# A shared MLP in fp32 on turned tiles that were kept, with the marks and the weight splits put at other steps

## The diff under test

The shared blocks no longer use split operands: one fp32 matmul for "up" from the turned tile that the logits used (all 8 are now kept in `xT`), and one for "down" from `hid`. Their turned copies, their splits of tile, hidden values and weights, and the second gelu into `hid_hi` are gone; the shared weights have a tile of their own, `w_shared`. The shared "down" follows its "up" by 3 steps in place of 4. In the routing stage no step stands beside the logits any more; three steps stand between the logits and the sum for the places. Marks begin at step 8 in place of 4, three units to two steps in place of one to one, and the list is finished at step 20 in place of 21. Weight splits of experts 0 and 1 come before the routing, those of 2 to 7 at steps 4, 6, ... 14; before, they came at steps 6, 9, ... 27. The statistics of a tile are taken two tiles ahead in place of three. To make room, temporary tiles of the routing lie in `gate_b` and `wz`.

```diff
-        ws = sb("ws", [P, 2, 2, HC * P], F32R)
+        w_shared = sb("w_shared", [P, 2, HC * P])
...
-        xT_all = sb("xT", [P, 2, TW])
+        xT_all = sb("xT", [P, TILES, TW])
...
-        LAG = HC
+        SHARED = TILES * HC
+        LAG, SHARED_LAG = HC, HC - 1
...
-        FIRST_MARKS = HC
-        ROWS_AT = FIRST_MARKS + UNITS + 1
-
-        def step_beside(i, first):
-
-            n = i - (4 if first else 1)
-            return n if 0 <= n < HC else None
+        FIRST_MARKS = 2 * HC
+        ROWS_AT = FIRST_MARKS + 2 * (UNITS - 1) // 3 + 2
+
+        def units_at(n):
+
+            return [u for u in range(UNITS) if FIRST_MARKS + 2 * u // 3 == n]
+
+        def weights_at(n):
+
+            return n // 2 if n % 2 == 0 and 2 <= n // 2 < EXPERTS else None
...
+        def down_at(n):
+
+            m = n - SHARED_LAG
+            return m if 0 <= m < SHARED else n - LAG if SHARED + LAG <= n < STEPS + LAG else None
...
+                if j < 0:
+                    nc.tensor.matmul(out[:], w_shared[:, 0, c * P:(c + 1) * P], xT_all[:, k], start=True, stop=True).then_inc(s["up_done"], 1)
+                    return
...
+                if j < 0:
+                    pe.wait_ge(*s.at("gelu_done", n + 1))
+                    nc.tensor.matmul(out[:], w_shared[:, 1, c * P:(c + 1) * P], hid[:, n % HC], start=(c == 0), stop=(c == HC - 1))\
+                        .then_inc(s["down_done"], 1)
+                    return
...
             turn_for_route(0)
-            take(0)
             for i in range(TILES):
                 if i + 1 < TILES:
                     turn_for_route(i + 1)
                 find_logits(i)
-                if step_beside(i, first) is not None:
-                    step(step_beside(i, first))
+            for n in range(HC - 1):
+                step(n)
             find_places()
+            step(HC - 1)
             for n in range(HC, STEPS + TAIL):
                 step(n)
-                if 0 <= n - FIRST_MARKS - 1 < UNITS:
-                    add_marks(n - FIRST_MARKS - 1)
+                for u in units_at(n - 1):
+                    add_marks(u)
...
-                if not hi_by_dve(n):
+                if n >= SHARED and not hi_by_dve(n):
                     nc.scalar.activation(hid_hi[:, n % RING], bank[up_bank(n)][:], ACT.Gelu_apprx_tanh, bias=bias)
...
-                pool.wait_ge(*s.at("taken", TILES + j - 2))
+                if j >= XIN:
+                    pool.wait_ge(*s.at("taken", j - XIN + 1))
+
+                pool.wait_ge(*s.at("up_done", HC * (TILES + j - 3) + 2))
...
             if first:
                 v.tensor_copy(before_r[:], before[:])
                 v.tensor_copy(every_r[:], every[:])
                 v.tensor_copy(column_no16[:], column_no[:])
+                split_weights(0)
+                split_weights(1)
             route()
-            for n in range(HC - 1):
-                step(n)
             if first:
                 dve.wait_ge(const_ready, CONSTS)
             find_spots()
-            step(HC - 1)
             for n in range(HC, STEPS + TAIL):
                 if n == ROWS_AT:
                     keep_rows()
                 step(n)
-                if first and n % 3 == 0 and n // 3 - 1 <= EXPERTS:
-                    split_weights(n // 3 - 1)
-                if 0 <= n - FIRST_MARKS < UNITS:
-                    mark(n - FIRST_MARKS)
+                if first and weights_at(n) is not None:
+                    split_weights(weights_at(n))
+                for u in units_at(n):
+                    mark(u)
...
-            for m in range(2, MLPS):
-                load_raw(m)
-                store_parts(m - 2)
+            for e in range(2, EXPERTS):
+                load_raw(e)
+                store_parts(e - 2)
+            store_parts(EXPERTS - 2)
             store_parts(EXPERTS - 1)
```

More of the change, by code:

```diff
@@ L207, in macaron_kernel @@
         top, top_at = (sb(k, [P, TOP, BLOCKS]) for k in ("top", "top_at"))
-        equal, ranked, rest = (sb(k, [P, BLOCKS, EXPERTS]) for k in ("equal", "ranked", "rest"))
+        for_while = [a.rearrange("p (n e) -> p n e", e=EXPERTS) for w in (gate_b[:].rearrange("p k n -> p (k n)"), wz[:].rearrange("p h n -> p (h n)"))
+                     for a in (w[:, q * BLOCKS * EXPERTS:(q + 1) * BLOCKS * EXPERTS] for q in range(4))]
+        equal, ranked, rest = for_while[0], for_while[1], for_while[4]
+        at_place = gate_b[:, 1].rearrange("p (k n e) -> p k n e", k=TOP, e=EXPERTS)
         lead = sb("lead", [P, BLOCKS])
@@ L213, in macaron_kernel @@
         picks_r = sb("picks_r", [P, BLOCKS * EXPERTS], F32R)
-        newly, upto, base = (sb(k, [P, EXPERTS, BLOCKS]) for k in ("newly", "upto", "base"))
+        newly, upto, base = (a.rearrange("p n e -> p (n e)").rearrange("p (e n) -> p e n", e=EXPERTS) for a in for_while[5:])
         place = sb("place", [P, BLOCKS, EXPERTS])
-        at_place = sb("at_place", [P, TOP, BLOCKS, EXPERTS])
         spot_f, spot_n, spot_hi, spot_lo = (sb(k, [P, TOP * BLOCKS]) for k in ("spot_f", "spot_n", "spot_hi", "spot_lo"))
@@ L239, in macaron_kernel @@
         b_dn_of = sb("b_dn_of", [P, LISTED])
+        shared_in = sem("shared_in")
         raw_in = [sem(f"raw_in_{n}") for n in range(2)]
@@ L257, in macaron_kernel @@
             marks_in=UNITS, rows_ready=1, xn_stored=16 * TILES,
-            table_ready=2, taken=NBLK, x_hi_ready=NBLK, x_lo_ready=NBLK, up_done=STEPS, gelu_done=STEPS, lo_done=STEPS,
+            table_ready=2, taken=LISTED, x_hi_ready=LISTED, x_lo_ready=LISTED, up_done=STEPS, gelu_done=STEPS, lo_done=STEPS - SHARED,
             down_done=STEPS, evicted=NBLK, back_in=NBLK, finished=NBLK, combined=TILES)
@@ L286, in halves, with w_up, w_dn @@
             return src.rearrange("p (h n) -> p h n", h=2)
[L288 to L294, removed]
+        def w_up(j, low, c):
+            return wr[:, j % WRING, 0, low, c * P:(c + 1) * P]
+        def w_dn(j, low, c):
+            return wr[:, j % WRING, 1, low, c * P:(c + 1) * P]
+        def down_at(n):
+            m = n - SHARED_LAG
+            return m if 0 <= m < SHARED else n - LAG if SHARED + LAG <= n < STEPS + LAG else None
         def hi_by_dve(n):
-            return n >= TILES * HC and n % HC == 1
+            return n >= SHARED and n % HC == 1
         def moe_pe(pe, s, first):
@@ L310, in find_logits @@
                     n = i * TB + b
-                    ins = nc.tensor.matmul(bank[2][:, n * EXPERTS:(n + 1) * EXPERTS], blk(xT_all[:, i % 2], b), wroute, start=True, stop=True)
+                    ins = nc.tensor.matmul(bank[2][:, n * EXPERTS:(n + 1) * EXPERTS], blk(xT_all[:, i], b), wroute, start=True, stop=True)
                 ins.then_inc(s["logits_in"], 1)
@@ L326, in add_marks, with take @@
                 ins.then_inc(s["marks_in"], 1)
[L328 to L336, removed]
+            def take(j):
+                pe.wait_ge(*s.at("xin_in", 16 * TB * (j // XIN + 1), j % XIN))
+                if j > 0:
+                    pe.wait_ge(*s.at("x_lo_ready", j))
+                turn(pe, bank[7], lambda b: xin[:, j % XIN, b]).then_inc(s["taken"], 1)
@@ L338, in up @@
             def up(n):
                 k, c, out = n // HC, n % HC, bank[up_bank(n)]
[L340 to L345, removed]
+                j = k - TILES
+                if n == 0 and first:
+                    pe.wait_ge(shared_in, 16)
@@ L346, in up @@
+                if j >= 0 and c == 0:
+                    pe.wait_ge(*s.at("x_lo_ready", j + 1))
+                    pe.wait_ge(*s.at("up_in", 16 * (j // WRING + 1), j % WRING))
                 if ups_before(n) > 0:
                     pe.wait_ge(*s.at("gelu_done", ups_before(n)))
-                nc.tensor.matmul(out[:], w_up(k, 0, c), xh[:, k % 2], start=True, stop=False)
-                nc.tensor.matmul(out[:], w_up(k, 1, c), xh[:, k % 2], start=False, stop=False)
-                nc.tensor.matmul(out[:], w_up(k, 0, c), xl[:, k % 2], start=False, stop=True).then_inc(s["up_done"], 1)
+                if j < 0:
+                    nc.tensor.matmul(out[:], w_shared[:, 0, c * P:(c + 1) * P], xT_all[:, k], start=True, stop=True).then_inc(s["up_done"], 1)
+                    return
@@ L352, in down @@
+                nc.tensor.matmul(out[:], w_up(j, 0, c), xh[:, j % 2], start=True, stop=False)
+                nc.tensor.matmul(out[:], w_up(j, 1, c), xh[:, j % 2], start=False, stop=False)
+                nc.tensor.matmul(out[:], w_up(j, 0, c), xl[:, j % 2], start=False, stop=True).then_inc(s["up_done"], 1)
             def down(n):
                 k, c, q, out = n // HC, n % HC, n % RING, bank[3 + n // HC % 2]
-                if c == 0:
[L355 to L362, removed]
+                j = k - TILES
+                if c == 0 and k >= 2:
+                    pe.wait_ge(*s.at("evicted", k - 1))
@@ new lines, in down @@
+                if j < 0:
[3 more added lines that the diff above has]
+                    return
+                if c == 0:
```

(110 more changed lines are left out.)

## What the kernel has to compute

```python
def _moe_forward(x, Wfc_s, bfc_s, Wproj_s, bproj_s, Wr, Wfc, bfc, Wproj, bproj):
    xf = x.reshape(Bb * Tt, C)                       # layer-normed tokens, C = 128
    shared = new_gelu(xf @ Wfc_s + bfc_s) @ Wproj_s + bproj_s        # hidden width 512
    logits = xf @ Wr                                 # 8 experts
    probs = softmax(logits); topk_p, topk_i = top_k(probs, 2); topk_p /= sum(topk_p)
    gate = zeros.at[token, topk_i].add(topk_p)
    for e in range(8):
        routed += (new_gelu(xf @ Wfc[e] + bfc[e]) @ Wproj[e] + bproj[e]) * gate[:, e:e + 1]
    return shared + routed
...
x = x + 0.5 * _L0_ffn_ref(_layernorm(x), ...)
```

## Where the time went without the edit

| | before |
|---|---|
| median of 3 runs | 1287.75 us (1278.14 to 1287.88) |
| the profiled execution | 1291.96 us, span 1290.2 us |
| TensorE (PE) busy | 1083.0 us, 84% |
| VectorE (DVE) busy | 889.1 us, 69% |
| ScalarE (ACT) busy | 713.7 us, 55% |
| GpSimd (POOL) busy | 680.9 us, 53% |
| mean granted clock of TensorE | 0.899 of full |

### One profiled run, no edit

The page is one execution under the profiler, slowest core; times in us unless marked ns, Lnnn a source line. Parts: engine busy times, 40 slices in busy tenths (PEclk is TensorE's granted clock), DMA queues, the critical chain, the costliest instruction groups (busy, mean ns, idle before and its releaser), DMA issues.

```text
span 1290.2 us, 16909 instructions
## 1 busy us (share of the span) xinstructions
PE 1083.0 (84%) x4992; PEld 781.9 (61%) x4992; DVE 889.1 (69%) x2421; ACT 713.7 (55%) x1346; POOL 680.9 (53%) x785
## 2 busy tenths in 40 slices
PE   5666899991888999999967679999934779999997
PEld 5444777881655676667636557888822445555553
DVE  6797587773778777787726796777752477677561
ACT  3366667771556765666533257777713335546532
POOL 4005456614798888877633007666337566654340
PEclk7698899996999999999985699999975699889897
DMA  7147568851000000000002003777711000000000
GB/s 228 46 169 253 204 214 229 245 168 49 25 14 15 13 14 13 14 6 1 1 1 66 0 29 127 226 246 242 225 49 41 12 17 17 21 25 9 9 16 17
DMA packets 67931, 107.01 MB, mean 83 GB/s; under 512 B 8320, under 2 KB 46208, under 8 KB 67840
## 3 DMA queue, kind: packets, MB, share of 16 engines
q1 hardware_dynamic: 57856, 85.46, 21.2%
q0 software_dynamic: 9984, 20.47, 5.4%
HBM read 79.16 MB, written 26.74 MB: 82 GB/s over the span
## 4 chain that ended last, share of the span: by engine, by line
PE 54%; DVE 15%; POOL 15%; issue 8%; ACT 6%; DMA 1%; POOLq 0%; SPq 0%; DVEq 0%; ACTq 0%
PE bank L192 6%; PE bank L348 4%; PE bank L350 4%; PE bank L349 4%; POOL wr L522 4%; PE bank L360 3%; PE bank L362 3%; PE bank L361 3%; PE bank L945 3%; PE bank L1434 2%; PE bank L939 2%; PE bank L1455 2%; PE bank L979 2%; POOL got L522 2%; PE bank L985 2%
## 5 line engine op out<-in xcount | busy, mean ns | idle before, releaser
L494 POOL DMA_INDIRECT spare_all<-xs,list_row x184 | 193.3, 1051 | 267.0 <-DVE list_row L618 151.7
L660 DVE TENSOR_TENSOR hid_lo<-hid,hid_hi 128x512 fp32r<-128x512 f32 x248 | 170.1, 689 | 95.4 <-ACT hid L437 48.7
L437 ACT ACTIVATE hid<-bank,b_up_of 128x512 f32<-128x512 f32 x184 | 125.3, 684 | 6.8 <-PE bank L350 1.2
L436 ACT ACTIVATE hid_hi<-bank,b_up_of 128x512 fp32r<-128x512 f32 x138 | 95.1, 689 | 54.9 <-PE bank L350 23.4
L192 PEld LDWEIGHTS bank<-ident,spare_all 128*128 128x128 f32 x568 | 75.6, 153 | 72.3 <-issue 60.2
L192 PE MATMUL bank<-ident,spare_all 128*128 128x128 f32 x568 | 94.1, 294 | 22.4 <-DVE spare_all L552 19.1
L1033 ACT ACTIVATE gate_b<-bank,head_rstd 128x128 f32<-128x128 f32 x256 | 72.8, 369 | 59.5 <-POOL head_rstd L1150 58.9
L522 POOL DMA_INDIRECT got<-ys,y_slots x64 | 68.9, 1077 | 46.8 <-DMA ys<-spare_all 32.7
L348 PE MATMUL bank<-xh,wr 128*128 128x512 f32 x184 | 81.5, 443 | 12.1 <-issue 11.2
L436 ACT ACTIVATE hid_hi<-bank,cols_sb 128x512 fp32r<-128x512 f32 x64 | 44.2, 691 | 85.0 <-PE bank L350 84.1
L1698 DVE TENSOR_TENSOR gate_b<-bank,spare_all 128x512 f32<-128x512 f32 x64 | 43.1, 687 | 53.2 <-PE bank L1455 50.4
(11 more groups left out here) (293 smaller groups left out, 2988.4 us busy)
## 6 DMA issues: line engine op xcount, KB each, us to landing
wr<-wq SPq DMA_DIRECT2D x92, 512.0 KB
ys<-spare_all SPq DMA_DIRECT2D x46, 256.0 KB
wq<-wr SPq DMA_DIRECT2D x16, 512.0 KB
got<-in_w_mlp SPq DMA_DIRECT2D x9, 512.0 KB, 5.1
xs<-spare_all SPq DMA_DIRECT2D x16, 256.0 KB, 2.4
spare_all<-xs,list_row POOLq DMA_INDIRECT x184
out_x<-X SPq DMA_DIRECT2D x8, 256.0 KB
got<-ys,y_slots POOLq DMA_INDIRECT x64
```

The costliest lines, as they stand in the source:

```text
L436: nc.scalar.activation(hid_hi[:, n % RING], bank[up_bank(n)][:], ACT.Gelu_apprx_tanh, bias=bias)
L437: nc.scalar.activation(hid[:, n % HC], bank[up_bank(n)][:], ACT.Gelu_apprx_tanh, bias=bias).then_inc(s["gelu_done"], 1)
L494: g.indirect_dma_start(out=xin[:, j % XIN, b], out_offset=None, in_=xs, in_offset=bass.IndirectOffsetOnAxis(ap=list_row[:, n:n + 1], axis=0))\
L660: v.tensor_tensor(hid_lo[:, q], hid[:, n % HC], hid_hi[:, q].bitcast(F32), ALU.subtract).then_inc(s["lo_done"], 1)
```

## On the chip

The kernel now needs 3.6% less time.

| | before | after |
|---|---|---|
| median | 1287.73 us (10 runs, 1278.14 to 1294.69) | 1238.4 us (10 runs, 1235.37 to 1246.31) |
| ratio | | 0.9635, 95% interval 0.9602 to 0.9667 |
| profiled execution, span | 1290.2 us | 1237.4 us |
| TensorE busy, VectorE busy | 1083.0 us, 889.1 us | 1071.0 us, 839.4 us |

The account below looks back on a forecast made before the run. VectorE was taken to bound the mixture layer's second run from routing to list; gains of 6, 16 and 6 us, 28 cut to 22, plus about 28 in the first run, gave about 50 us: 1238 us, range 1218 to 1264.

Parts of the forecast that it names:

- Logits sooner: Mixture layer's second run, before routing: fewer up steps and turned tiles in TensorE's queue cut VectorE's logits wait, about 6 us.
- VectorE's splits: Mixture layer's second run, first routing operation to list: 21 hidden and five x splits leave VectorE, about 16 us.
- Shorter steps behind the list: Mixture layer's second run: two fp32 matmuls of 0.60 us replace six, last twelve steps about 15 us, gaining about 6 us.
- The first run: Mixture layer in the first stage: first listed block starts about 28 us sooner, moving with earlier weight splits, stores and marks.
- The sum: Both runs of the mixture layer: 28 us cut to 22 in the second, about 28 in the first, about 50 us.
- The strongest way to end slower: Shared steps: fp32 matmuls at half clock, 1.20 us each, 32 steps take 96 us, kernel 1295 us; chance of slower 0.05.

## Review

### Why the prediction was right, and which of its steps was not

The forecast was 1238 us in a range of 1218 to 1264; measured were 1238.4. The main cause is the one it gave: the mixture layer's list of rows was held up by VectorE, and the fp32 shared MLP takes 16.1 us of VectorE work out of that stretch. In the second run the stretch from the first routing operation to the list went from 58.82 to 43.95 us. With 9.5 us of operations of the split's size put back on VectorE, and nothing else changed, that stretch grew to 50.20 us and the kernel from 1238.4 to 1246.9 us (a ratio to before of 0.9762, interval 0.9693 to 0.9831). The new places of marks and weight splits put alone into the old kernel gave a ratio to it of 0.9966 (0.9917 to 1.0016); fp32 with the old places of both gave 0.9718 (0.9667 to 0.9769), and the change 0.9635 (0.9602 to 0.9667). The last two intervals touch, so the places may be worth something beside the fp32 MLP (6 us by the medians); they are not the main cause.

TensorE's rows say the same from the other side. From the first routing operation to the first listed block of the second run it was busy for 58.56 of 78.98 us before and for 61.86 of 64.43 us after: it is busy for 3.3 us more and stands still for 2.6 us in place of 20.4. What TensorE waits for between routing and list in the second run (line waited for and releaser: us in total, times, longest), before:

```profile
PE bank L324 <- DVE marks_hi L606: 12.0, 11, 3.5
PE bank L317 <- DVE picks_r L570: 5.6, 1, 5.6
```

and after:

```profile
PE bank L336 <- DVE marks_hi L618: 1.7, 3, 0.7
PE bank L329 <- DVE picks_r L582: 0.9, 1, 0.9
```

Not run apart were the smaller parts of the change: no step beside the logits, the splits of experts 0 and 1 ahead of the routing, statistics two tiles ahead, and "down" 3 steps behind "up". What is said of them below is read from the traces.

Term by term:

- **Logits sooner, expected 6 us in the second run: 7.4 us, right.** With four up steps and the second turned copies out of TensorE's queue, the time to the first routing operation fell from 33.50 to 26.11 us, and by 5.6 us in the first run. TensorE's busy time in that stretch fell by 7.2 us, from 27.39 to 20.17 us. The size came out by luck: the forecast took 0.4 us for an fp32r matmul, which is how long one record lasts at full clock. The clock granted here was 0.52 before, near the lower of its two levels (1.2 of 2.4 GHz), and the distance from one such matmul to the next was 0.43 us (695.18 to 695.61 us on TensorE's timeline). VectorE still waits 6.58 us there for the logits, at a mean granted clock of 0.55.
- **VectorE's splits, expected 16 us: 14.9 us, right.** The places had little part in it: fp32 with the old ones took 46.02 us. TensorE is now busy for 41.38 of the stretch's 43.95 us, so by these rows more work taken from VectorE could have brought at most about 2.6 us. VectorE's waits in it:

```profile
DVE top L575 <- PE bank L323: 6.6, 1, 6.6
DVE marks_lo L617 <- PE bank L336: 3.2, 1, 3.2
DVE wz L593 <- PE bank L330: 0.5, 1, 0.5
```

  In the 3.2 us VectorE stands ready for the third unit of marks, for which it needs a buffer of the first back, while TensorE still works on the steps queued ahead of that sum.
- **Shorter steps behind the list, expected 6 us: -0.3 us. This step failed.** The forecast took 0.60 us for an fp32 matmul from the mean of a row of another fp32 line, said that two of them replace six fp32r ones, and from this that twelve steps take about 15 us where eleven took 21. That row's figure is for one record, and each such matmul leaves two: the row counts 128 where the code calls 64 (8 heads, 8 tiles). On the timeline of TensorE after, "x2" are the two records of one matmul:

```profile
736.29 1.02 PE L370 MATMUL bank<-hid,w_shared 128*128 128x512 f32 x2
...
737.15 1.02 PE L357 MATMUL bank<-xT,w_shared 128*128 128x512 f32 x2
...
738.01 1.02 PE L370 MATMUL bank<-hid,w_shared 128*128 128x512 f32 x2
...
738.87 0.60 PE L192 MATMUL bank<-ident,acc 128*128 128x128 f32 x4
```

  From 737.15 to 738.01 us it is 0.86 us for one, 1.72 for a step. Before, six fp32r matmuls took 780.37 - 778.97 = 1.40 us:

```profile
778.97 0.40 PE L348 MATMUL bank<-xh,ws 128*128 128x512 f32 x1
...
779.21 0.40 PE L349 MATMUL bank<-xh,ws 128*128 128x512 f32 x1
...
780.14 0.40 PE L362 MATMUL bank<-hid_lo,ws 128*128 128x512 f32 x1
...
780.37 0.40 PE L348 MATMUL bank<-xh,ws 128*128 128x512 f32 x1
```

  So at full clock a shared step became dearer on TensorE. Between list and first listed block of the second run its timeline holds eleven "up" steps in 20.48 us after (TensorE was in its twelfth from the end when the list was written) and ten in 20.16 us before. The Trainium skill, page "FP8 and Floating Point Precision", section "TensorE Precision Notes", says that true FP32 goes through the array in four passes. The trace agrees nearly: 0.86 us against 1.40 / 6 = 0.23 is 3.7 times.
- **The first run, expected 28 us: 22.1 us. Too large, and its mechanism only partly right.** The forecast let the first listed block start sooner because the weight splits, which held it up, end at step 14 in place of 27. That wait did go: list to first listed block takes 20.47 in place of 30.21 us, with TensorE busy all through. But the start no longer follows the splits: the last one ended at 75.15 us, 34.8 us ahead of the first listed block, where before it had ended at 117.28 us, 14.8 us ahead. With the splits of experts 2 to 7 put back to every third step alone, the last ended at 86.67 us, no wait came back (20.48 us), and the first listed block started at 102.98 us, 6.9 us sooner than with the change. Splits at every second step were more than the path needed and cost time ahead of the list: routing to list gained only 6.8 us, with VectorE standing 9.2 us for ScalarE's part of the splits; with every third step it took 50.78 in place of 57.16 us. The last weight split before, after, and with every third step:

```profile
116.02 1.26 DVE L647 TENSOR_TENSOR wr<-got,wr 128x1024 fp32r<-128x1024 f32 x1
...
73.92 1.23 DVE L659 TENSOR_TENSOR wr<-got,wr 128x1024 fp32r<-128x1024 f32 x1 [1.51 <-ACT wr L420]
...
85.45 1.22 DVE L659 TENSOR_TENSOR wr<-got,wr 128x1024 fp32r<-128x1024 f32 x1 [2.94 <-ACT wr L420]
```

  Which of the other parts of the change removed the wait was not run apart.
- **The sum.** That it came within 1 us is luck. The second run had been cut from 28 to 22 us for waits between marks and TensorE, about what the failed step was worth, and the 6 us missing in the first run were made good by gains outside the sum: 1.7 us between the first listed block of the first run and the end of the second stage (681.66 - 132.04 = 549.6 us before, 657.83 - 109.90 = 547.9 after), and 7.1 us in the last stage, whose code is unchanged.

The last stage stays open. Between the two profiled executions the spans differ by 52.8 us where the medians differ by 49.3, and 7.1 of the 52.8 us lie behind the last use of the mixture layer's rows at its start: 1290.2 - 963.77 = 326.4 us before, 1237.4 - 918.09 = 319.3 us after. The end of that stage, before:

```profile
1205.00:1290.20 85.20, 74.43 (x276) 43.70 (x275) 37.46 (x78) 29.55 (x53) 23.40 (x32) 0.88 0.05 13
```

and after:

```profile
1159.30:1237.40 78.10, 66.46 (x267) 38.72 (x265) 37.45 (x78) 28.64 (x52) 23.39 (x32) 0.96 0.05 14
```

The granted clock is 0.88 in the one and 0.96 in the other, for the same code. The other three kernels with the fp32 shared MLP have about 318 to 320 us there too, and the one with new places alone 330, in an execution of 1291.92 us that was its slowest of ten. Part of the 7.1 us can be the choice of execution: other executions of the kernel before ran from 1276.25 us at a mean granted clock of 0.924 to 1294.21 us at 0.905. Why the clock is held better there was not tested.

The strongest way to end slower that the forecast named, fp32 matmuls at half clock all along, did not come: the granted clock was 0.96 from routing to list in the second run, with TensorE busy for 41.38 of 43.95 us; before, it was 0.82, with 40.21 of 58.82 us busy.

### What to carry to other kernels

Before replacing several cheap matmuls by one dear one, ask which engine sets the end of that stretch: here TensorE's part of a step grew from 1.40 to 1.72 us and the kernel still gained 3.65%, because the exact product needs no splits on VectorE. Take the cost of an operation from the distance between two on the timeline, and compare the count of a row with the calls in the code, before its mean is used. Work that waits for another engine or a transfer should not stand in the queue ahead of work that is on the path: here weight splits put earlier than needed held up the marks behind them.

### What was not expected of the hardware

One fp32 matmul of 128x128 by 128x512 appears as two records and takes 0.86 us at full clock, 3.7 times one fp32r matmul (0.23 us). The last stage, with the same instructions, took 326 and 330 us in the two kernels with fp32r in the shared MLP, and 318 to 320 us in the four with fp32, at a granted clock of 0.88 and 0.96 in its last quarter for the kernels before and after; one profile each, and the cause is open.
